# A mixture-of-experts transformer block on one core: the routing stage's first data is loaded in the attention before it, it marks slots by broadcast comparisons, and loads the first expert's data itself

### Which function is being tuned?

```python
x = x + tanh(g_xattn[0]) * xattn0(layernorm(x), ctx, ctx, mask, ...)   # 16 heads of 16
x = x + tanh(g_ffn[0]) * ffn0(layernorm(x), expert_tokens, W1, b1, W2, b2, W3, b3)
x = x + tanh(g_xattn[1]) * xattn1(layernorm(x), ctx, ...)              # 8 heads of 64, a null key
x = x + tanh(g_ffn[1]) * ffn1(layernorm(x), Wg, bg, We, be)

def ffn0(x, expert_tokens, W1, b1, W2, b2, W3, b3):      # 8 experts, the best 2 of each token, hidden 1024
    scores = einsum('bnd,ed->bne', x, expert_tokens)
    _, topk_idx = top_k(scores, 2)
    for i in range(8):
        w = mean(topk_idx == i, axis=-1, keepdims=True)
        outputs = outputs + expert_mlp(x, W1[i], b1[i], W2[i], b2[i], W3[i], b3[i]) * w
    return outputs
```

### What was edited?

Three parts. (1) Six loads of routing (the first context rows, the two parts of the first attention output, the output weights, the key weights, two small ones) are issued by the first attention's DMA queue after its last own load, into buffers that later serve as the ring of weight chunks. The first attention and routing are now built inside the expert stage's function, in the same order as before. (2) The 64 small comparisons that fill the two tables become two comparisons of 128x640 for the high part, four of 128x1024 for the low part, and two multiplications by the token number on the pool engine; the list products wait for the pool's result and for eight marks at a time. (3) Routing's end gathers the first tile's rows, and loads the first expert's first six weight chunks once the expert's number is known and the buffers are free; the expert stage starts with chunk six. One more scope of buffers, and so one more barrier, closes after routing.

```diff
@@ -472,6 +473,13 @@
 def stage_attention(nc, tag, heads, dh, q_s, k_s, v_s, o_s, bias_s, null_s=None, null_kv=None, clear=None):
+
+    LATER[tag] = (nc, tag, heads, dh, q_s, k_s, v_s, o_s, bias_s, null_s, null_kv)
+    if null_kv is not None:
+        attend(*LATER[tag])
+
+
+def attend(nc, tag, heads, dh, q_s, k_s, v_s, o_s, bias_s, null_s=None, null_kv=None, ahead=None):
@@ -783,6 +791,10 @@
                             sync.dma_start(sn[:], null_s[b]).then_inc(sn_loaded, 16)
                     if j % group == 0:
                         load_v(b, j // group)
+            if ahead:
+                for i in range(2):
+                    stored[i].wait(sync, 32 * groups // 2)
+                ahead(sync)
         @block.tensor
         def _(pe):
...
@@ -1091,6 +1103,11 @@
 def stage_route(nc, x, o0s, wo, bo, gate, tokens, b1, b2, b3, x1s, xgs, pos_s, tile_s, bias_s):
+
+    LATER["route"] = (nc, x, o0s, wo, bo, gate, tokens, b1, b2, b3, x1s, xgs, pos_s, tile_s, bias_s)
+
+
...
@@ -1100,12 +1117,40 @@
         LATER[name] = keep.enter_context(nc.sbuf_tensor(f"keep_{name}", shape, dt))
         return LATER[name]
     pos, tile_i, list_i = kept("pos", [P, TOP, NB], I32), kept("tile_i", [P, J], I32), kept("list_i", [P, SB], I32)
+    ring = LATER["ring"] = ExitStack()
+    raw = LATER["raw"] = [ring.enter_context(nc.sbuf_tensor(f"raw{i}", [P, HID], F32)) for i in range(RING)]
+    LATER["first_rows"] = ring.enter_context(nc.sbuf_tensor("first_rows", [P, TS, D], F32))
+    LATER["raw_loaded"] = [nc.alloc_semaphore(f"raw_loaded{i}") for i in range(RING)]
+    LATER["first_loaded"], LATER["w1"], LATER["w2"] = nc.alloc_semaphore("first_loaded"), w1, w2
+    with Space(nc, "r_first") as early:
+        bo_row, g_raw = early.sb("bo_row", [P, D]), early.sb("g_raw", [P, 1])
+        rows0, ot0, ot20, wk_raw = (raw[i][:].rearrange("p (a n) -> p a n", a=a) for i, a in enumerate((QT, KC, KC, KC)))
+        w_raw = raw[4][:, 0:KC * D].rearrange("p (a n) -> p a n", a=KC)
+        wo_loaded, wk_loaded, loaded = early.sem("wo_loaded"), early.sem("wk_loaded"), early.sem("loaded")
+        rows_first, o_first = early.sem("rows_first"), early.sem("o_first")
+
+        def ahead(sync):
+            sync.dma_start(rows0[:], ctx[0, 0:NT, :].rearrange("(s p) d -> p s d", p=P)).then_inc(rows_first, 16)
+            for piece, to in enumerate((ot0, ot20)):
+                sync.dma_start(to[:], o0s[0, piece].rearrange("(c p) t -> p c t", p=P)).then_inc(o_first, 16)
+            sync.dma_start(w_raw[:], wo.rearrange("(c p) n -> p c n", p=P)).then_inc(wo_loaded, 16)
+            sync.dma_start(wk_raw[:], wkv[:, 0:I1].rearrange("(c p) n -> p c n", p=P)).then_inc(wk_loaded, 16)
+            sync.dma_start(bo_row[:], row_of(bo, D)).then_inc(loaded, 16)
+            sync.dma_start(g_raw[:], row_of(gate, 2)[:, 0:1]).then_inc(loaded, 16)
+
+        attend(*LATER["a0"], ahead)
+        route(nc, x, o0s, tokens, b1, b2, x1s, bias_s, w_raw, wk_raw, bo_row, g_raw, rows0, ot0, ot20,
+              wo_loaded, wk_loaded, loaded, rows_first, o_first)
+
+
+def route(nc, x, o0s, tokens, b1, b2, x1s, bias_s, w_raw, wk_raw, bo_row, g_raw, rows0, ot0, ot20,
+          wo_loaded, wk_loaded, loaded, rows_first, o_first):
+    ctx, k1s, xns = LATER["ctx"], LATER["k1s"], LATER["xns"]
+    pos, tile_i, list_i = LATER["pos"], LATER["tile_i"], LATER["list_i"]
     with Space(nc, "r") as sp:
-        w_raw = sp.sb("w_raw", [P, KC, D])
         w_hi, w_lo = sp.sb("w_hi", [P, KC, D], F32R), sp.sb("w_lo", [P, KC, D], F32R)
-        wk_raw = sp.sb("wk_raw", [P, KC, I1])
         wk_hi, wk_lo = sp.sb("wk_hi", [P, KC, I1], F32R), sp.sb("wk_lo", [P, KC, I1], F32R)
-        bo_row, tanh_g, g_raw = sp.sb("bo_row", [P, D]), sp.sb("tanh_g", [P, 1]), sp.sb("g_raw", [P, 1])
+        tanh_g = sp.sb("tanh_g", [P, 1])
         eps, ident, ones, tri = (sp.sb("eps", [P, 1]), sp.sb("ident", [P, P]), sp.sb("ones", [P, P]),
                                  sp.sb("tri", [P, P]))
         tok_t = sp.sb("tok_t", [P, KC, E])
...
@@ -1215,6 +1259,17 @@
                       allow_small_or_imprecise_dtypes=True).then_inc(made, 1)
             for b in range(1, B):
                 merge(b)
+            for k in range(TOP):
+                at = at_high[:, k * NB:(k + 1) * NB, :]
+                pool.wait_ge(split_at, k + 1)
+                pool.tensor_tensor(at, at.bitcast(F32), token[:].unsqueeze(2).broadcast_to([P, NB, SB]), ALU.mult
+                                   ).then_inc(token_at, 1)
+            pool.wait_ge(stored, 16 * (2 * B + 1))
+            pool.wait_ge(list_made, 1)
+            for i in range(TS):
+                pool.indirect_dma_start(LATER["first_rows"][:, i, :], None, xns,
+                                        bass.IndirectOffsetOnAxis(ap=list_i[:, i:i + 1], axis=0)
+                                        ).then_inc(LATER["first_loaded"], 16)
         @block.sync
         def _(sync):
@@ -1245,12 +1300,6 @@
                 sync.dma_start(xns[b * S:(b + 1) * S, :].rearrange("(s p) d -> p s d", p=P),
                                xn[:, b * QT:(b + 1) * QT, :]).then_inc(stored, 16)
-            load_rows(0)
-            load_o(0)
-            sync.dma_start(w_raw[:], wo.rearrange("(c p) n -> p c n", p=P)).then_inc(wo_loaded, 16)
-            sync.dma_start(wk_raw[:], wkv[:, 0:I1].rearrange("(c p) n -> p c n", p=P)).then_inc(wk_loaded, 16)
-            sync.dma_start(bo_row[:], row_of(bo, D)).then_inc(loaded, 16)
-            sync.dma_start(g_raw[:], row_of(gate, 2)[:, 0:1]).then_inc(loaded, 16)
             load_x(0)
             load_o(1)
             sync.dma_start(tok_raw[:], tokens).then_inc(loaded, 16)
@@ -1271,6 +1320,15 @@
                 if b == 0:
                     sync.wait_ge(b_moved, 2)
                     sync.dma_start(bias_s.rearrange("e p c -> p e c"), bcols[:]).then_inc(stored, 16)
+            sync.wait_ge(tiles_made, 1)
+            sync.wait_ge(o_ready, B)
+            sync.wait_ge(w_ready, KC)
+            sync.wait_ge(wk_ready, KC)
+            sync.wait_ge(u_full, UN * (2 * B - 2) + KC)
+            e0 = sync.value_load(tile_i[0:1, 0:1], min_val=0, max_val=E - 1)
+            for q in range(RING):
+                src = LATER["w1"][e0, q * P:(q + 1) * P, :] if q < KC else LATER["w2"][e0, (q - KC) * P:(q - KC + 1) * P, :]
+                sync.dma_start(LATER["raw"][q][:], src).then_inc(LATER["raw_loaded"][q], 16)
             sync.wait_ge(stored, 16 * (2 * B + 1))
             for i in range(2):
                 sync.wait_ge(k_stored[i], 32 * B)
@@ -1358,8 +1416,10 @@
             pe.matmul(tot_ps, ones[:], flat, start=True, stop=True)
             pe.matmul(rank_ps, tri[:], flat, start=True, stop=True).then_inc(counted, 1)
             for n in range(TOP * NB):
-                if n % 4 == 0:
-                    pe.wait_ge(marked, n // 4 + 1)
+                if n % NB == 0:
+                    pe.wait_ge(token_at, n // NB + 1)
+                if n % 8 == 0:
+                    pe.wait_ge(marked, n // 8 + 1)
                 ins = pe.matmul(list_ps, at_low[:, n, :], at_high[:, n, :], start=(n == 0), stop=(n == TOP * NB - 1))
             ins.then_inc(listed, 1)
...
@@ -1554,33 +1614,36 @@
             steps.link(dve.tensor_scalar(low_i[:], pos[:], P - 1, None, ALU.bitwise_and))
             steps.link(dve.tensor_copy(low_f[:], low_i[:]))
             steps.link(dve.tensor_tensor(high_f[:], pos_f[:], low_f[:], ALU.subtract))
-            for n in range(TOP * NB):
-                k, t = n // NB, n % NB
-                dve.tensor_scalar(at_low[:, n, :], iota_p[:], low_f[:, k, t:t + 1], None, ALU.is_equal)
-                ins = dve.tensor_scalar(at_high[:, n, :], iota_b[:], high_f[:, k, t:t + 1], token[:, t:t + 1],
-                                        ALU.is_equal, ALU.mult)
-                if n % 4 == 3:
-                    ins.then_inc(marked, 1)
+            for k in range(TOP):
+                dve.tensor_tensor(at_high[:, k * NB:(k + 1) * NB, :], iota_b[:].unsqueeze(1).broadcast_to([P, NB, SB]),
+                                  high_f[:, k, :].unsqueeze(2).broadcast_to([P, NB, SB]), ALU.is_equal
+                                  ).then_inc(split_at, 1)
+            flat_low = low_f[:].rearrange("p k t -> p (k t)")
+            for n in range(0, TOP * NB, 8):
+                dve.tensor_tensor(at_low[:, n:n + 8, :], iota_p[:].unsqueeze(1).broadcast_to([P, 8, P]),
+                                  flat_low[:, n:n + 8].unsqueeze(2).broadcast_to([P, 8, P]), ALU.is_equal
+                                  ).then_inc(marked, 1)
             dve.wait_ge(listed, 1)
-            dve.tensor_copy(list_i[:], list_ps)
+            dve.tensor_copy(list_i[:], list_ps).then_inc(list_made, 1)
 def stage_experts(nc, xgs, tile_s, bias_s, w1, w2, w3, ys):
+    route_first(w1, w2, *LATER["route"])
     b2, b3, tile_e, list_i, xns = LATER["b2"], LATER["b3"], LATER["tile_i"], LATER["list_i"], LATER["xns"]
```

(34 more changed lines are left out.)

### What does the profiler show before the change?

The page is one execution under the profiler, slowest core; times in us unless marked ns, Lnnn a source line. Parts: engine busy times, 40 slices in busy tenths (PEclk is TensorE's granted clock), DMA queues, the critical chain, the costliest instruction groups (busy, mean ns, idle before and its releaser), DMA issues. The chain is left out here.

```text
span 2448.1 us, 46729 instructions
## 1 busy us (share of the span) xinstructions
PE 2162.1 (88%) x13572; PEld 1864.8 (76%) x13572; DVE 1806.7 (74%) x3313; ACT 1570.7 (64%) x2815; POOL 460.6 (19%) x518
## 2 busy tenths in 40 slices
PE   7599899899996767999999999987869999994898
PEld 6488687687785656999999999986757777773676
DVE  5799899899996567767767767644458777884565
ACT  3399799798895325667666666643358787883343
POOL 1230030210000102000100100005023243333243
PEclk9799999999998887999999999998889999997798
DMA  7621221212113855756656666728465455445100
GB/s 252 230 73 40 65 73 48 70 47 61 43 39 100 266 189 204 246 206 233 239 205 237 234 217 233 248 88 271 173 170 130 109 129 123 125 102 190 49 18 18
DMA packets 228354, 354.59 MB, mean 145 GB/s; under 512 B 79095, under 2 KB 137100, under 8 KB 228158
## 3 DMA queue, kind: packets, MB, share of 16 engines
q1 hardware_dynamic: 211246, 310.97, 39.6%
q0 software_dynamic: 9232, 28.83, 3.6%
q10 hardware_dynamic: 7680, 12.59, 2.1%
HBM read 271.34 MB, written 76.62 MB: 142 GB/s over the span
## 5 line engine op out<-in xcount | busy, mean ns | idle before, releaser
L1002 DVE TENSOR_TENSOR a_pt_lo<-a_t,a_pt_hi 128x512 fp32r<-128x512 f32 x768 | 501.5, 685 | 100.2 <-ACT a_pt_hi L896 79.6
L896 ACT ACTIVATE a_pt_hi<-a_t 128x512 fp32r<-128x512 f32 x768 | 432.5, 599 | 129.6 <-PE a_t L816 73.5
L816 PE MATMUL a_t<-a_ident,a_p 128*128 128x128 f32 x3072 | 430.0, 279 | 31.9 <-DVE a_pt_lo L1002 30.7
L889 ACT ACTIVATE a_p<-a_s,a_nmax 128x1024 f32<-128x1024 f32 x384 | 429.1, 1118 | 44.5 <-DVE a_nmax L994 34.5
L816 PEld LDWEIGHTS a_t<-a_ident,a_p 128*128 128x128 f32 x3072 | 357.4, 141 | 119.2 <-DVE a_pt_lo L1002 48.8
L1938 DVE TENSOR_TENSOR e_w_lo<-e_raw,e_w_hi 128x1024 fp32r<-128x1024 f32 x276 | 325.1, 1229 | 35.1 <-ACT e_w_hi L1833 34.5
L829 PE MATMUL a_o<-a_pt_hi,a_vz 128*128 128x512 f32 x768 | 339.4, 442 | 10.2 <-issue 7.2
L994 DVE CUSTOM_DVE_ANT_0 a_s<-a_s,a_bias 128x1024 f32<-128x1024 f32 x256 | 313.0, 1223 | 4.1 <-PE a_s L805 2.6
L805 PE MATMUL a_s<-a_ks,a_qs 128*128 128x512 f32 x768 | 270.5, 407 | 43.9 <-DMA a_ks<-k0s 20.2
L830 PE MATMUL a_o<-a_pt_lo,a_vz 128*128 128x512 f32 x768 | 304.4, 396 | 0.0
L1833 ACT ACTIVATE e_w_hi<-e_raw 128x1024 fp32r<-128x1024 f32 x276 | 276.8, 1087 | 25.8 <-DMA e_raw<-in_L_ffn_W_dram 12.7
(11 more groups left out here) (394 smaller groups left out, 4225.2 us busy)
## 6 DMA issues: line engine op xcount, KB each, us to landing
e_raw<-in_L_ffn_W_dram SPq DMA_DIRECT2D x276, 512.0 KB, 5.6
a_ks<-k1s SPq DMA_DIRECT2D x64, 256.0 KB
a_ks<-k0s SPq DMA_DIRECT2D x192, 64.0 KB
k1s<-r_k_hi SPq DMA_DIRECT2D x8, 1024.0 KB, 4.3
k1s<-r_k_lo SPq DMA_DIRECT2D x8, 1024.0 KB, 7.0
v1s<-g_v_st SPq DMA_DIRECT2D x8, 1024.0 KB, 5.6
a_qs<-q1s SPq DMA_DIRECT2D x64, 128.0 KB
a_kl<-k1s SPq DMA_DIRECT2D x32, 256.0 KB
```

The source lines that it names most:

```text
L816: ins = pe.transpose(t_ps[t % 2][:, u * P:(u + 1) * P], p[j % NP][:, u, t * P:(t + 1) * P], ident[:])
L889: act.activation(p[j % NP][:, t, :], s_ps[t % 2][:], ACT.Exp, bias=nmax[:, jb, t:t + 1], scale=-1.0, accum_out=sums[:, jb, t:t + 1]).then_ ...
L896: act.activation(pt_hi[t % NB4][:], t_ps[t % 2][:], ACT.Copy).then_inc(hi_moved.sem, 1)
L1002: dve.tensor_tensor(pt_lo[t % NB4][:], t_ps[t % 2][:], pt_hi[t % NB4][:].bitcast(F32), ALU.subtract).then_inc(lo_moved.sem, 1)
```

### How fast was the old version?

| | |
|---|---|
| median of 3 runs | 2460.63 us (2457.39 to 2463.63) |
| the profiled execution | 2449.81 us, span 2448.1 us |
| granted TensorE clock, mean | 0.938 |
| busy share: PE / DVE / ACT / POOL | 88% / 74% / 64% / 19% |
| DMA | 354.59 MB, mean 145 GB/s |
| a VectorE subtraction of 128x1024 float32 (L1938) | 1229 ns mean |
| a VectorE subtraction of 128x512 float32 (L1002) | 685 ns mean |

### Faster or slower?

The edit saved 0.84% of the run time.

The kernel after takes 2439.1 us (median of 4 runs, 2435.58 to 2441.66); the kernel before, in runs beside it, 2459.0 us (4 runs, 2455.96 to 2463.63). The ratio is 0.9916, with a 95% interval of 0.9894 to 0.9939: about 20 us faster, 15 to 26 by the interval.

The account below looks back on a forecast made before the run. The prediction took waits at two seams, not an engine, to bound the kernel where the change acts. Gains of about 4.5, 4 and 3.5 us, 12 us off 2460.6, gave 2448.6 us, between 2441 and 2457.

Parts of the forecast that it names:

- the three waits: Waits at routing's start, from the marks to the list's cast, and from there to the first expert product: 12 us together.
- The early loads: At routing's start: projection begins near 786 instead of 791.06 us, a gain of about 4.5 us.
- The bias loads: At routing's start: issued sooner, they should just keep up; no gain of their own was given.
- The marks: From 913.19 us to the list's cast: the cast comes near 923.5 instead of 927.43, gain about 4 us.
- TensorE's 32 list products: Between marks and cast: they bind, needing about 7.5 us after the first mark near 916 us.
- The comparisons: In the marks: six broadcast comparisons take about 6.5 us, the pool's multiplications about 1.5 us each.
- The first expert's data: From the list's cast to the first expert product: about 10.5 us instead of 14, gain about 3.5 us.
- The extra barrier: Before the first expert product: one more barrier of about 1 us, included in the estimated 10.5 us.
- the stages behind keep their rhythm: Stages after the seams: they start earlier by the 12 us sum and otherwise keep their rhythm.
- The rival: TensorE's granted clock: a mean lower by about 0.01 loses roughly 20 us, giving 2469 us; chance of slower 0.07.
- The base: Whole kernel before the change: 2460.6 us, from which the 12 us sum was taken.

### Why was the prediction right about the three waits and wrong in its sum?

**The main cause.** The prediction was 2448.6 us, between 2441 and 2457: 12 us off 2460.6. The change made the kernel 20 us faster, 2439.1 against 2459.0 us (ratio 0.9916, interval 0.9894 to 0.9939), and 19 us in a second set of runs, 2439.8 against 2458.9. Eleven of them are three waits cut short at the seams between stages, each seen in the traces: the way from the first attention's last stores to routing's first projection fell from 16.1 to 10.5 us, the marks and the list from 14.2 to 11.4, and the way from the list to the first expert product from 14.3 to 11.7. The other 8 to 10 us stand in the medians without any of the three parts: a kernel with the shared buffers, the new order of building and the extra barrier, but with all loads and marks as before, took 2449.3 us beside 2458.9 (ratio 0.9961, 0.9945 to 0.9978), and in a second set of runs 2448.0 beside 2456.2 (0.9969, 0.9953 to 0.9985). What makes them is not shown. From that kernel to the whole change the medians fell by 9.5 us (2449.3 to 2439.8).

**The early loads, said to be worth 4.5 us: right in kind, worth 5.6.** The prediction had the identity, a merge of 2.35 us and the splits left behind the barrier, and that is what the trace has: the projection waits 3.50 us for VectorE's split and not for a DMA. Its own two times, 791.06 and 786, are 5.1 us apart. The bias loads did keep up, as it assumed: the transposes of the biases began at 787.95 us, when the projection was over, without a wait. With only these loads added to the rewrite the way fell from 15.4 to 10.5 us.

**The marks, said to be worth 4 us: right in kind, worth 2.8.** TensorE's 32 list products bind, 7.4 us against a forecast of 7.5 (though eight times the 1.04 us that four of them took in before, on which it was based, would be 8.3); but the first began 3.9 us after the first mark and not 2.8. The comparisons were priced as if the pool engine's multiplications beside them cost VectorE nothing. In the kernel after the first two comparisons of 128x1024 ran beside the multiplications and took 2.28 and 2.27 us; the later two, alone, took 1.21.

**The first expert's data, said to be worth 3.5 us: right in kind, worth 2.6.** The prediction had about 10.5 us left of 14.3, which would have been 3.8; 11.7 were left. The rows are no longer waited for; the pool's constants behind the barriers end the wait now. From the second gather's end (919.93) to the pool's next instruction (923.20) took 3.3 us, where before it took 1.9 us from the list's cast (927.43) to the pool's first instruction (929.32). The extra barrier, charged with about 1 us, is the smaller part of that: with one more barrier alone added to before, the way from the cast to the pool's first instruction took 2.3 us. In the totals this part of the change did not show: 2440.3 us without it, 2439.8 with it.

**The step that failed: everything outside the three waits was put at nothing.** The prediction took its sum off the time before and let "the stages behind keep their rhythm". Its only term for the rest of the rewrite (shared buffers, another order of building) was a barrier of about 1 us, and its range reached about 8 us to either side. The three terms make 11 us in the trace, so they are not the step. Where it had nothing, the kernel with the rewrite alone measured 9.6 and 8.2 us less than before in the median.

**What stays open.** Whether the rewrite itself makes those 8 to 10 us is not known. No single piece of it that was run shows them. Moving the addresses of the first attention and routing alone gave a ratio of 1.000 (0.9978 to 1.0021), one more barrier alone 0.9995 (0.9974 to 1.0017), and the rewrite with the first attention at its old addresses 0.9984 (0.9965 to 1.0002). No trace shows them either: without the three waits the span is 2403 us in the trace of before, and 2408 and 2402 in two traces of the rewrite alone; but single executions scatter by more than 8 us. A copy of before, nothing changed, came out at 0.9978 (0.9954 to 1.0002), 5.5 us below its own reference. So at least some of the 8 to 10 us may come from nothing in the program; that the rewrite gives more than the copy is not shown. Part of the scattering can be seen: in 17 runs of before the time ran from 2449.1 to 2465.0 us, and fell by about 2.4 us for each 0.001 of mean granted clock (correlation -0.82); the mean clock of these runs was 0.9378, that of the kernel with the rewrite only 0.9396. The clock need not come first, though. In one trace of before VectorE and the pool met in the final stage, TensorE stood idle for 4.66 us, and the clock behind that was 0.72 in ten microseconds; in a trace of the copy they did not meet, TensorE was idle for 1.60 us, and the clock behind it was 1.00. The stage took 248.8 and 243.6 us.

**The rival.** The prediction's counter-case was a mean clock lower by about 0.01, which would cost 20 us. It came out higher, 0.944 in the profiled execution against 0.938, and about 0.940 in six other runs of the kernel after. That is not a gain of its own beside the seams: the stretches that were cut stood at 0.50 in before (780 to 790 us and 912 to 944 us), so that shorter ones raise the mean by themselves. The base counted too: 2460.63 us, the median of three runs, stands in the upper half of the runs of before (the median of 17 was 2458.9, of 35 others 2455.5).

### What carries over to other kernels?

Waits at a barrier between stages can be priced from the timeline: take each wait's releaser away, and read what ends the next one; here that gave 12 us against 11. Where the new work puts two engines side by side, look whether they slow each other: here that took about 1 us off one of the three terms. Read the total against a copy of the same program run like any other kernel, and build the rewrite without its parts as a run of its own; here 8 to 10 us of the measured gain came with none of the parts in, and no trace holds them. Terms of 1 to 3 us are judged by their wait in the trace, since a total that scatters by 15 us will not show them.

### What did the runs show of the hardware that was not expected?

VectorE and the pool engine slowed each other down on operands in SBUF, the on-chip memory. In the timeline of the kernel after, in narrow windows, the pool's first multiplication runs from 906.04 to 907.81, VectorE's first large comparison from 906.61 to 908.89, and the pool's second multiplication from 907.78 to 910.01:

```profile
906.04 1.77 POOL L1265 TENSOR_TENSOR r_at_high<-r_at_high,r_token 128x640 fp32r<-128x640 f32 x1 [66.86 <-DVE r_at_high L1618]
...
906.61 2.28 DVE L1623 TENSOR_TENSOR r_at_low<-r_iota_p,r_low_f 128x1024 fp32r<-128x1024 f32 x1
...
907.78 2.23 POOL L1265 TENSOR_TENSOR r_at_high<-r_at_high,r_token 128x640 fp32r<-128x640 f32 x1
```

The view of the marks' tile gives 1212 ns as the shortest and 2283 ns as the longest of the four comparisons of one shape:

```profile
L1623 DVE TENSOR_TENSOR r_at_low<-r_iota_p,r_low_f x4: 1212/1744/2283, 906.6 to 912.2; 128x1024 fp32r<-128x1024 f32 x4
```

Each of the overlapping instructions ends about 1.1 us after the other engine's one, as if the two took turns. The Trainium skill, SBUF — State Buffer, "Who interferes with whom", says that a VectorE instruction with two inputs in SBUF contends with a GpSimd instruction that reads SBUF, and that the ports they share are an exclusive lock; the trace agrees with it (2.28 us beside the pool, 1.21 alone). No run here put the multiplications on another engine, so what they cost the seam, about 1 us by these rows, is an estimate.

The same meeting took place in the final stage in three of the eleven traces, one of the two of before's program among them, and there VectorE's four operations of 128x256 took 3.1 to 3.6 us together and not 1.67. The stage was then 5 to 9 us longer; the largest of the three parts was worth 5.6. That the meeting is the cause is read from the order of the rows; no run kept the two apart on purpose.

Executions of one program also differ in where the granted clock stands. The Trainium skill, TensorE: Matmul & The Clock Gate, "What's actually happening", says that the number of slow products at a start varies between runs of one kernel; the traces of before and of its copy agree: of the first products of 128x512, 8 took 0.62 us or more in the one, where the ninth took 0.42, and 12 in the other.
